# Two-layer transformer block with experts: GpSimd starts the first batch's side sums only when the second batch's shares are set

### What is the reference?

```python
xn = x / maximum(norm(x), 1e-12)
logits = xn @ sn - sigmoid(gates)
gated = relu(logits)                      # at least 2 experts are kept by a fallback
w = softmax(where(mask > 0, gated, -inf)) # the "shares" of 16 experts
y = einsum('nc,ech->neh', x, proj)        # for q, k and v
q, k, v = einsum('ne,neh->nh', w, y)
o = softmax(q @ k.T / sqrt(128)) @ v
out = einsum('enh,ehc->nc', einsum('ne,nh->enh', w, o), o_proj)
```

### Which lines change?

GpSimd gets one more wait. Before its loops of side sums it waits until both batches' shares are set (`w1_r` counts them). The operations themselves and their order on every engine stay.

```diff
@@ -418,6 +418,7 @@
                 link(pool.tensor_tensor(row, row, mv[:, b, 1:2], ALU.mult))
                 link(pool.tensor_scalar(row, row, float(D), TINY, ALU.mult, ALU.max))
                 pool.tensor_tensor(row, row, mhalf[:, 0:1], ALU.pow).then_inc(rn_r, 1)
+            pool.wait_ge(w1_r, B)
             for b in range(B):
                 for m, e in enumerate(BY_ACT[b]):
                     n = count_to(BY_ACT, b, e)
```

### Where does the old version spend its time?

The page is one execution under the profiler, slowest core; times in us unless marked ns, Lnnn a source line. Parts: engine busy times, 40 slices in busy tenths (PEclk is TensorE's granted clock), DMA queues, the critical chain, the costliest instruction groups (busy, mean ns, idle before and its releaser), DMA issues.

```text
span 106.1 us, 2442 instructions; the slowest of 8 cores (103.1 to 106.1 us)
## 1 busy us (share of the span) xinstructions
PE 91.6 (86%) x863; PEld 72.0 (68%) x863; DVE 70.2 (66%) x208; ACT 54.0 (51%) x136; POOL 59.7 (56%) x105
## 2 busy tenths in 40 slices
PE   5999987998979699999995699979992899899860
PEld 1499644754669599997982465459991799788850
DVE  4561895355608546696268832567999967899892
ACT  4124609882698665782900648117662134656640
POOL 7680059804499996378999200274088126372770
PEclk9999999999999999999589999999999959999997
DMA  2786299999891000000000000000000000000000
GB/s 42 165 110 111 93 408 317 234 297 290 329 398 60 3 6 0 0 0 0 6 0 0 0 6 0 0 0 0 0 6 3 0 0 0 0 0 6 0 25 25
DMA packets 2765, 7.80 MB, mean 74 GB/s; under 512 B 313, under 2 KB 1473, under 8 KB 2626
## 3 DMA queue, kind: packets, MB, share of 16 engines
q1 hardware_dynamic: 2610, 7.52, 24.5%
q10 hardware_dynamic: 144, 0.13, 0.5%
HBM read 7.52 MB, written 0.13 MB: 72 GB/s over the span
## 4 chain that ended last, share of the span: by engine, by line
PE 54%; DVE 28%; ACT 7%; issue 7%; POOL 2%; DVEq 0%; POOLq 0%; ACTq 0%
DVE neg_max L484 6%; PE banks L1199 6%; PE banks L1052 5%; PE banks L81 5%; PE banks L1036 5%; PE banks L83 4%; PE banks L82 4%; PE banks L978 3%; PE banks L1081 3%; PE banks L1043 3%; PE banks L995 2%; DVE q L491 2%; PE banks L1023 2%; DVE qkv L701 2%; DVE pv L701 2%
## 5 line engine op out<-in xcount | busy, mean ns | idle before, releaser
L344 POOL TENSOR_TENSOR proj_qkv_low<-proj_qkv,proj_qkv_high 128x384 fp32r<-128x384 f32 x16 | 15.6, 1000 | 4.8 <-ACT proj_qkv_high L782 4.8
L81 PE MATMUL banks<-proj_qkv_high,tT_high 128*128 128x256 f32 (+1 forms) x40 | 13.8, 346 | 2.6 <-DVE qkv L701 2.5
L82 PE MATMUL banks<-proj_qkv_low,tT_high 128*128 128x256 f32 (+1 forms) x40 | 12.8, 320 | 0.0
L83 PE MATMUL banks<-proj_qkv_high,tT_low 128*128 128x256 f32 (+1 forms) x40 | 12.8, 319 | 0.0
L821 ACT ACTIVATE probs<-banks 128x512 f32<-128x512 f32 x16 | 8.2, 602 | 7.8 <-PE banks L1052 7.8
L484 DVE TENSOR_REDUCE neg_max<-banks 128x16 f32<-128x2048 f32 x4 | 9.1, 2287 | 2.9 <-PE banks L1052 2.9
L81 PEld LDWEIGHTS banks<-proj_qkv_high,tT_high 128*128 128x128 f32 x40 | 8.3, 207 | 3.5 <-DVE qkv L701 3.0
L912 ACT ACTIVATE scaled<-banks,ex 128x384 f32<-128x384 f32 (+1 forms) x11 | 5.9, 533 | 8.5 <-PE banks L83 8.5
L978 PE MATMUL banks<-warm 128*128 128x512 bf16 x25 | 8.5, 421 | 1.1 <-POOL warm L355 1.1
L1199 PE MATMUL banks<-ew,hidden 128*128 128x128 f32 x64 | 8.3, 277 | 0.8 <-ACT vaug L797 0.8
L1199 PEld LDWEIGHTS banks<-ew,hidden 128*128 128x128 f32 x64 | 7.7, 191 | 1.1 <-issue 1.0
(11 more groups left out here) (208 smaller groups left out, 254.7 us busy)
## 6 DMA issues: line engine op xcount, KB each, us to landing
proj_qkv<-in_proj_qkv SPq DMA_DIRECT2D x4, 768.0 KB, 17.5
ew<-in_ew SPq DMA_DIRECT2D x4, 512.0 KB, 10.6
proj_o<-in_proj_o SPq DMA_DIRECT2D x1, 1024.0 KB, 21.1
attn<-in_attn SPq DMA_DIRECT2D x1, 384.0 KB, 12.6
attn<-in_attn SPq DMA_DIRECT2D x2, 128.0 KB, 2.9
rows<-in_rows SPq DMA_DIRECT2D x1, 140.0 KB, 11.3
x_res<-in_x ACTq DMA_DIRECT2D x1, 128.0 KB, 3.2
ctx<-in_ctxT SPq DMA_DIRECT2D x1, 128.0 KB, 3.0
```

The source lines that it names most:

```text
L81: pe.matmul(out, ah, bh, start=first, stop=False)
L82: pe.matmul(out, ah, bl, start=False, stop=False)
L83: return pe.matmul(out, al, bh, start=False, stop=last)
L344: pool.tensor_tensor(l, whole, f32(h), ALU.subtract).then_inc(w_low, 1)
```

### What were the times without the change?

| what | value |
|---|---|
| time, median of 3 runs | 108.34 us (107.83 to 108.70) |
| the profiled execution | 107.97 us |
| its span, slowest core (core 6) | 106.1 us, mean granted TensorE clock 0.962 |
| its fastest core (core 2) | 103.1 us, clock 1.000 |
| busy, share of the span | PE 86%, DVE 66%, ACT 51%, POOL 56% |
| from 78 to 82 us (core 6) | PE busy 2.10 of 4.00, DVE 3.83, ACT 1.65, POOL 3.57 |
| granted clock 82 to 86 and 86 to 90 us (core 6) | 0.80 and 0.77; 1.00 in the stretches beside them |
| second batch's shares set, core 6 and core 2 | 81.42 us and 79.41 us |
| first batch's join begins, core 6 and core 2 | 86.87 us and 84.03 us |

### What was predicted before the run?

VectorE was taken to set the pace: over 2 us gained ahead of the join, about 1.3 left, perhaps 0.3 lost there, up to 0.7 more on core 6, only 0.5 on core 2; taken as 1.0, giving 107.3 us (106.4 to 108.4).

### Did it help?

The edit saved 1.1% of the run time.

| | before | after |
|---|---|---|
| time, median | 108.08 us (107.83 to 108.70, 6 runs) | 107.05 us (106.70 to 107.20, 6 runs) |
| ratio | | 0.9886, 95% interval 0.9847 to 0.9925 |
| profiled execution, its slowest core's span | 107.97 us, 106.1 us | 106.70 us, 104.8 us |
| last stage, median of 8 cores | 30.48 us | 29.37 us |
| last stage, from least to most | 29.47 to 30.71 us | 29.34 to 29.42 us |

The change made the kernel 1.1% faster. Every ratio is to the kernel before in the same set of runs.

What follows compares the result with a forecast made beforehand.

Steps and rivals of the forecast that it cites:

- faster by over 1%: Whole kernel: one of three forecast outcomes, chance 0.46, against 0.44 for within 1% and 0.10 for slower by over 1%.
- VectorE would get back 1.7 us: Second batch's shares on VectorE: set at about 79.7 us instead of 81.42, once GpSimd no longer runs beside them.
- the join would then wait some 1.3 us for the late side sums: First batch's join: VectorE ready near 84.2 us, side sums ending about 85.5 us, so about 1.3 us of waiting.
- 84.2 us: Ahead of the first batch's join: the time near which VectorE would be ready; the join began at 86.87 us before.
- the join would lose some 0.3 us beside GpSimd: First batch's join: may lose some 0.3 us, since GpSimd then starts the next batch's sums beside it.
- a core with full clock would gain 0.5 us: Core 2's join, started at 84.03 us before: its side sums would end at 83.5 us, a gain of only 0.5 us.
- with the half-clock stretch up to 0.7 us of later waiting would go on core 6: Core 6: if TensorE's half-clock stretch goes with its 2 us idle, up to 0.7 us of later waiting goes too.
- The sum of 1.0 us: Whole kernel, set by the slowest core: the total gain taken, 1.0 us, giving 107.3 us.

### Why was the prediction right, and which of its steps were off?

The kernel took 107.05 us where 107.3 us was predicted, within 106.4 to 108.4; faster by over 1% was the likeliest case, though barely (0.46 against 0.44), and the measured 1.1% has an interval of 0.8 to 1.5%. Below, the join is the pair of VectorE operations that adds GpSimd's side sums and VectorE's own two sums of the first batch; the stage, or last stage, runs on each core from the moment at which the first batch's shares are set to the end of VectorE's last operation. Point by point:

- **That VectorE would get back 1.7 us.** Right. The second batch's shares were set 7.75 us after the first's before and 6.02 us after, on the median of eight cores: 1.73 us. Two small operations fell from 0.99 and 0.69 us to 0.17 and 0.23 us once GpSimd was idle beside them. The Trainium skill, "SBUF — State Buffer", section "SBUF: two separate sides", says that VectorE and GpSimd share one pair of SBUF ports, as an exclusive lock held for a whole instruction, and that a VectorE operation in a two-port mode needs it, and one with two SBUF inputs too when the GpSimd operation reads SBUF. The trace agrees for two inputs: additions that read their product from PSUM took 0.60 to 0.62 us with GpSimd beside them and without, and the same addition with its product in SBUF took up to 0.95 us beside GpSimd and 0.61 us without. In which mode the 0.69 us operation ran, no run shows.
- **That the join would then wait some 1.3 us for the late side sums.** Right: 1.20 us. The time at which VectorE would be ready for it, 84.2 us, was right by luck: it lies 2.7 us ahead of the 86.87 us of before, and a reason was given for only 1.7 us of that. Most of the other 1.0 us is waiting for products under the half clock, 0.81 us on core 6, which the prediction priced only behind the join. The sums kept their 5.75 us and ended at 85.43 us on core 2, the slowest core after, where some 85.5 us was predicted for core 6, the slowest before.
- **That the join would lose some 0.3 us beside GpSimd.** Under-sized for most cores: its two operations took 1.06 and 0.89 us, against 0.55 and 0.56 us on four cores of before, which is 0.84 us more. On the other four part of that was paid before too: 0.74 and 0.91 us on cores 0 and 2, where 0.3 us is right, and 0.55 and some 1.06 us on cores 5 and 7.
- **That a core with full clock would gain 0.5 us.** This step failed. The 0.5 us is what the join's start gains, and the prediction's own 0.3 us for the join was not taken off it. On core 2 the join starts 0.4 us sooner (12.35 us into the stage before, 11.95 us in the median after), but takes 0.3 us longer, ends 0.1 us sooner (14.10 and 14.01 us), and the stage ends 0.1 us sooner (29.47 and 29.37 us).
- **That with the half-clock stretch up to 0.7 us of later waiting would go on core 6.** Right as far as it went: from the join's end to the stage's end that core took 16.06 us before and 15.36 us after. But it was put beside the gain as an extra, and with the waits ahead of the join the clock is nearly all of the gain.
- **The sum of 1.0 us** was taken between a slow core's gain and core 2's 0.5 us. Measured are 1.03 us in the kernel (108.08 and 107.05 us) and 1.11 us in the median last stage, made up of other parts than the prediction had, so that its closeness is in part luck. The other 0.2 us between 107.3 and 107.05 us lies in the starting point: the prediction started from 108.34 us, the median of three executions, and six gave 108.08 us.

**The main cause.** VectorE, no longer held up by GpSimd, frees the PSUM bank of the second batch's first product some 1.5 us earlier (that product starts 6.9 us into the stage, and not 8.5 us), so TensorE waits 0.75 us there and not 2.0 us. In the kernel before, seven of eight cores fell to 1.2 GHz for 3.4 us, one just ahead of that wait's end and six 0.7 to 2.3 us behind it; VectorE then waited 0.6 to 1.2 us for products ahead of the first batch's join, and their last stage took 30.23 to 30.71 us, against 29.47 us on the core that kept 2.4 GHz. After the change no core falls in this stage, and all take 29.4 us. The kernel before with only that wait filled by eight idle products, and VectorE still held up, has its stage at 29.5 us on all eight cores and takes 107.19 us, beside 108.70 us for the kernel before in the same runs (ratio 0.986, the change's own is 0.989). So the clock is shown to be 1.0 us of the stage's 1.1 us. The Trainium skill, "TensorE: Matmul & The Clock Gate", section "What's actually happening", says that the clock is gated to half by how busy the array has been of late; the traces agree in that the half level came around a wait of 2.0 us on seven of eight cores, and on none of sixteen with the same wait filled.

The change protects the stage in a second way. With a 1.9 us wait of TensorE put back into the changed kernel, four of eight cores fell to half clock again, but their stages took only 29.46 to 29.61 us, against 29.4 us on the others: VectorE has 1.2 us of waiting ahead of the join, which took up part of the delay of the products, and on three of the four the join, begun 0.6 to 0.7 us later, fell mostly between GpSimd operations and took 1.2 us from start to end in place of 2.1 us.

**Where VectorE's 1.73 us went.** It was given back at the first batch's join, to the late sums and to the stretch beside GpSimd's next ones. With the side sums cut to 16 columns the join started 1.4 us and ended 1.7 us sooner, the stage shrank to 27.6 us and the kernel took 105.21 us, beside 108.70 us for the kernel before in the same runs. With only the second batch's sums held back until the join is done, the join took 0.56 and 0.56 us again, and ended 0.8 us sooner, but the stage gained only 0.2 us, as a later small operation then took 0.70 us in place of 0.18 us.

What stays open: why one core of before kept its clock through the same 2.0 us wait, and why four of eight kept it through the wait put back. The length of the wait didn't decide it there: the core with the longest, 1.96 us, kept 2.4 GHz, and one with 1.85 us fell. Open too is where the filled kernel's 1.5 us come from when its stage shows 1.0 us, and whether the 0.1 to 0.2 us that the wait put back costs in the stage reach the whole kernel: with two executions in its ratio the times are too few to say.

### What carries over to other kernels?

Moving a helper engine's work out of the way of the pacing engine's small SBUF operations frees those, but the work still has to end before its reader: add its full length to its new start and compare that with the moment its reader is ready. If the reader then waits, the freed time is not a gain but slack, and slack can still pay where it keeps TensorE fed. Compare cores of one execution with and without a half-clock stretch before putting a price on a freed chain: here that comparison alone, 29.47 against 30.48 us, points at the clock's part, and filling the wait confirms it.

### What did the runs show of the hardware?

- A 2.0 us wait of TensorE between products went with 3.4 us at half clock on seven of eight cores, and one of 1.85 to 1.96 us on four of eight; waits of 0.75 and 1.79 us in the changed kernel were not followed by it on any core in this stage. On core 0 of the kernel before the fall came 0.3 us ahead of the wait's end, on core 6 2.3 us behind it. Eight bf16 products of 512 columns in the wait kept 2.4 GHz through this stage on all 24 cores profiled so.
- Beside GpSimd additions of about 0.7 to 1 us a VectorE operation on 128x16 values took 0.99 us in place of 0.17 us, and one on 128x384 took 1.06 us in place of 0.55 us: the smaller operation lost more (0.8 us against 0.5 us), so the loss doesn't go by the operation's size. GpSimd's five additions took the same in all (5.75 us from first start to last end) in the kernel before and in the changed one.
